# GpSimd takes the product of a screening step, VectorE the copy of the turned tokens, in a two-block transformer kernel

**Trace summary.** The page is one execution under the profiler, slowest core; times in us unless marked ns, Lnnn a source line. Parts: engine busy times, 40 slices in busy tenths (PEclk is TensorE's granted clock), DMA queues, the critical chain, the costliest instruction groups (busy, mean ns, idle before and its releaser), DMA issues. The chain is left out here.

```text
span 874.3 us, 11043 instructions; the slowest of 8 cores (867.4 to 874.3 us)
## 1 busy us (share of the span) xinstructions
PE 641.2 (73%) x3704; PEld 338.2 (39%) x3704; DVE 690.6 (79%) x1133; ACT 484.7 (55%) x681; POOL 297.0 (34%) x252
## 2 busy tenths in 40 slices
PE   2788988999999734655666652993539926999995
PEld 1333343434444322222232231642417723665653
DVE  1698999998888959999999993676447463888886
ACT  2356665666666524968899983672235433444331
POOL 2537467576775558999100002000010200000000
PEclk9699999999999976999999995996859957999999
DMA  6930110000005043222000000001010003111102
GB/s 164 287 97 13 37 37 13 25 13 13 25 13 192 2 138 103 73 73 85 24 1 0 1 1 24 1 1 52 19 24 1 1 1 109 55 38 54 55 1 49
DMA packets 30928, 41.83 MB, mean 48 GB/s; under 512 B 4369, under 2 KB 25234, under 8 KB 30610
## 3 DMA queue, kind: packets, MB, share of 16 engines
q1 hardware_dynamic: 30674, 40.54, 15.3%
q0 software_dynamic: 192, 0.52, 0.2%
HBM read 26.37 MB, written 14.68 MB: 47 GB/s over the span
## 5 line engine op out<-in xcount | busy, mean ns | idle before, releaser
L1572 PE MATMUL psum<-w_gu,ffn_in_h 128*128 128x512 f16 x384 | 97.3, 392 | 62.0 <-ACT ffn_in_h L1658 44.6
L1668 ACT ACTIVATE ffn_x<-psum 128x1536 f16<-128x1536 f32 x64 | 93.9, 1468 | 25.2 <-DVE ffn_in_fold L1805 22.6
L2293 PE MATMUL psum<-res,moe_w 128*128 128x512 f16 x408 | 95.7, 386 | 16.4 <-DVE moe_w L2343 16.4
L1043 DVE SCALAR_TENSOR_TENSOR wide<-wide 128x1024 f32<-128x1024 f32 x64 | 94.8, 1482 | 2.2
L1572 PEld LDWEIGHTS psum<-w_gu,ffn_in_h 128*128 128x128 f16 x384 | 33.2, 100 | 117.7 <-ACT ffn_in_h L1658 52.2
L1492 POOL TENSOR_SCALAR res<-res,rstd,shift 128x256 f32<-128x256 f32 x64 | 77.8, 1230 | 0.2 <-DVE shift L210 0.2
L801 PE MATMUL psum<-front_wo,wide 128*128 128x256 f32 x256 | 63.8, 392 | 11.2 <-ACT wide L921 10.7
L947 ACT ACTIVATE wide<-wide 128x1024 f32<-128x1024 f32 x64 | 65.4, 1057 | 7.6 <-DVE wide L1043 7.2
L727 POOL TENSOR_TENSOR res<-res,front_y 128x512 f32<-128x512 f32 x32 | 42.7, 1333 | 79.3 <-ACT front_y L933 79.3
L720 POOL TENSOR_SCALAR wide<-res,rstd,shift 128x256 f32<-128x256 f32 x64 | 52.8, 834 | 47.1 <-DVE shift L561 47.1
L790 PE MATMUL psum<-wide,front_wq 128*128 128x512 f32 x128 | 66.7, 646 | 1.3 <-ACT wide L921 0.8
(11 more groups left out here) (300 smaller groups left out, 1268.6 us busy)
## 6 DMA issues: line engine op xcount, KB each, us to landing
res<-x SPq DMA_DIRECT2D x16, 512.0 KB, 10.4
h_spill<-res SPq DMA_DIRECT2D x32, 256.0 KB, 2.3
moe_raw<-expert_cols SPq DMA_DIRECT2D x17, 384.0 KB, 3.1
wide<-mask0T SPq DMA_DIRECT2D x22, 128.0 KB, 2.7
k_spill<-keys SPq DMA_DIRECT2D x1, 2048.0 KB, 7.0
v_spill<-values SPq DMA_DIRECT2D x1, 2048.0 KB, 13.5
front_mask<-mask0T SPq DMA_DIRECT2D x10, 128.0 KB, 2.7
front_ctx_t<-ctx_T SPq DMA_DIRECT2D x1, 1024.0 KB, 8.2
```

Of the source, the lines that this page charges most:

```text
L1043: nc.vector.scalar_tensor_tensor(t, t, 0.0, t, ALU.is_equal, ALU.subtract).then_inc(s["filled"], 1)
L1572: last = nc.tensor.matmul(g.psum[:, 3 * j + b, :], h16[:, n % 2, k, j, :], w_gu[:, 0, k, S * b:S * (b + 1)], start=(k == 0), stop=(k == KC ...
L1668: nc.scalar.activation(x[:, n % 2, j, GATE:UP + 1, :].rearrange("p m n -> p (m n)"), banks, ACT.Abs, scale=1.0 / WS)
L2293: last = nc.tensor.matmul(g.psum[:, 2 * (u % 2) + q, :], w[:, x % WBUF, a, at:at + INTER], h_t[:, b, k, c * S:(c + 1) * S], start=(k == 0 ...
```

**Starting point.**

- time, median of 3 runs: 875.1 us (874.16 to 875.39)
- profiled execution, its own time: 876.05 us
- span of its slowest core (core 4): 874.3 us
- spans of the eight cores: 867.4 to 874.3 us
- mean granted TensorE clock, median of either die: 0.912 and 0.909
- busy over the span: TensorE, VectorE, ScalarE, GpSimd: 641.2, 690.6, 484.7, 297.0 us
- busy in 440 to 480 us (40 us): TensorE, VectorE, ScalarE, GpSimd: 26.60, 40.00, 35.94, 0.00 us
- granted clock in that stretch: 1.00

**Reference program.**

```python
def act_qdq(x):
    qmax = 2.0 ** (ACT_BITS - 1) - 1.0
    scale = jnp.maximum(jnp.max(jnp.abs(x)) / qmax, 1e-12)      # one scale for the whole tensor
    return jnp.clip(jnp.round(x / scale), -qmax - 1.0, qmax) * scale

def _L0_ffn_ref(x, w_gate, w_up, w_down):                        # x: 16 x 512 tokens of 256, weights 768 x 256
    x = act_qdq(x)
    up = act_qdq(x @ lpbq_dequant(w_up).T)
    gate = act_qdq(x @ lpbq_dequant(w_gate).T)
    sig = fixed_qdq_u16(jax.nn.sigmoid(gate))
    gate = act_qdq(gate * sig)
    o = act_qdq(gate * up)
    return o @ lpbq_dequant(w_down).T

x = x + _L0_ffn_ref(_layernorm(x, axis=-1), ...)
```

**Modification.** The product of gated and up goes from VectorE to GpSimd, where product n-8 stands ahead of the layer norm of step n, and the last eight follow it. The copy of the turned tokens from PSUM goes from ScalarE to VectorE, where the copy for step n+1 takes the place in iteration n that the product of step n had. Buffers and other instructions stay as they are.

```diff
@@ gpsimd
+                def multiply(n):
+                    pool.wait_ge(s["silu"], STEP * (n + 1))
+                    nc.gpsimd.tensor_tensor(x[:, n % 2, :, PROD], x[:, n % 2, :, GATED], x[:, n % 2, :, UP], ALU.mult).then_inc(s["prod"], 1)
+
                 for n in range(8, STEPS):
+                    multiply(n - 8)
                     apply(n)
                     if n in (12, 16, 20):
                         t = (n - 12) // 4
                         pool.wait_ge(s["w_hi"], t + 1)
                         nc.gpsimd.tensor_tensor(w_parts[:, t, 1], ratio[:, t], w_parts[:, t, 0], ALU.subtract).then_inc(s["w_lo"], 1)
+                for n in range(STEPS - 8, STEPS):
+                    multiply(n)
@@ scalar
-                def halve(n):
-                    act.wait_ge(s["h_t"], n + 1)
-                    if n >= 2:
-                        act.wait_ge(s["product"], STEP * (n - 1))
-                    nc.scalar.copy(h16[:, n % 2].rearrange("p k j q -> p (k j q)"), g.psum[:, 6 + n % 2, :]).then_inc(s["h16"], 1)
-
-                halve(0)
                 for n in range(STEPS):
...
-                        if j == 0 and n + 1 < STEPS:
-                            halve(n + 1)
@@ vector
-                def multiply(n):
-                    dve.wait_ge(s["silu"], STEP * (n + 1))
-                    nc.vector.tensor_tensor(x[:, n % 2, :, PROD], x[:, n % 2, :, GATED], x[:, n % 2, :, UP], ALU.mult).then_inc(s["prod"], 1)
+                def halve(n):
+                    dve.wait_ge(s["h_t"], n + 1)
+                    if n >= 2:
+                        dve.wait_ge(s["product"], STEP * (n - 1))
+                    nc.vector.tensor_copy(h16[:, n % 2].rearrange("p k j q -> p (k j q)"), g.psum[:, 6 + n % 2, :]).then_inc(s["h16"], 1)
...
+                halve(0)
                 for n in range(STEPS + 1):
                     if n < STEPS:
                         h_peak(n)
-                        multiply(n)
+                    if n + 1 < STEPS:
+                        halve(n + 1)
                     if n:
                         dve.wait_ge(s["fold2"], n)
...
                     if n < STEPS:
                         dve.wait_ge(s["prod"], n + 1)
...
                         fold(n, 1)
```

**Forecast.** A two-step loop of waits, 13.7 us, was to set the pace: 31 steps of 6.8 us, about 5 for subtractions and 3 for the last product gave 50 us more, shaded to 47: 922 us, range 898 to 944.

**Outcome.** New time over old: 1.098, so slower.

The changed kernel takes 960.39 us (959.67 to 960.98) against 874.63 us for the kernel before, ratio 1.098 (95% interval 1.096 to 1.100): 86 us slower, 38 us more than predicted and outside the range.

A forecast was written before the change was run, and what follows sets the result against it.

The forecast's parts named there:

- a loop of waits: Screening: silu, GpSimd's product, fold 1 to peak, next copy, six matmuls, activations, silu; 13.7 us per two steps; slower 95%.
- 3.1 us for a product on GpSimd: Product in the loop: length taken from GpSimd's nearest old row, 1,536 elements of a partition.
- the start: Screening's beginning: first copy stands behind VectorE's weight work, so the first silu pair ends near 356 us.
- the first six matmuls at 1.5 us: TensorE's part of the loop, between copy and activations: 1.5 us, taken from the old rows.
- the forecast loop: Screening's loop over two steps: 13.7 us, 6.8 a step, with ScalarE and VectorE both waiting in it.
- 24 x 6.8 + 5 = 168 us: First 24 steps: 6.8 us each, plus about 5 us for three GpSimd subtractions that delay products.
- the last eight steps like the others: End of the screening: the same 6.8 us a step, as all 31 steps were counted alike.
- The shading: Sum cut from 50 to 47 us more: GpSimd maybe faster on half-precision inputs, early steps slower than 5.2 us before.
- the end at 523 us: Last fold 1 of the kernel before, against which the forecast set its own near 575 us.
- the collision: GpSimd's product slowed by VectorE's traffic to 4.6 us: 0.75 us more a step, for 945 us.

**Why the prediction was right in its direction and wrong in its size.**

**Right: the change is clearly slower, through a loop of waits.** The prediction said that VectorE's instruction order would tie the product on GpSimd to the next copy, through fold 1, and the copy to the product two steps on, through matmuls and activations. The trace shows the ring with these members: TensorE waits 118 us for the copy, ScalarE 127 us for the matmuls, GpSimd 69 us for ScalarE and VectorE 65 us for GpSimd. The screening's step went from 5.5 to 8.0 us (folds 1 from 360.0 to 609.0 us, 31 intervals), which is 79 of the 86 us; the other 6 are the first fold 1, which comes that much later than before. That the place of the copy matters was shown with no product on GpSimd at all: with only the copy moved to VectorE the kernel took 919.2 us, and 898.9 us when the same copy stood ahead of fold 1.

**Right: 3.1 us for a product on GpSimd.** Measured 3.08 us at the least and 3.18 in the mean, against 0.95 us on VectorE.

**Right: the start.** The first silu pair, whose matmuls wait for the first copy behind VectorE's work on the weights, was forecast to end near 356 us; the first product on GpSimd starts at 356.9.

**Wrong, the main term: the first six matmuls at 1.5 us.** The prediction took TensorE's time from the old trace, where the granted clock was 1.00. The six took 2.8 us instead. In the changed kernel TensorE waits for mostly 5.0 to 6.8 us in every second step, and its matmuls then follow each other at 0.43 us, not 0.25: the lower of its two levels, 1.2 GHz instead of 2.4. Copy to activations is 3.5 us instead of 2.1, and a pair of steps takes 15.1 us, not 13.7. With TensorE kept busier by turning the tokens five times, two cores ran at a granted clock of 1.00 from 470 to 520 us, and there the pair took 14.0 us, 0.3 from the forecast loop at the clock that it assumed. In part that is luck: GpSimd was then full (busy for 19.84 of 20 us), as its product and the norm, delayed by the folds, need 6.9 us a step or 13.9 a pair, a second limit that the prediction did not add up. Over the first 24 steps the real steps take 187.4 us, 19 more than the forecast of 24 x 6.8 + 5 = 168 us; twelve pairs at 1.4 us are 17 of them. The clock is a part of the loss and not its main cause: at 14.0 us a pair is still 3.6 us above the 10.4 of the kernel before (5.2 us a step).

**Wrong: the last eight steps like the others.** The prediction let folds keep their old lengths. When GpSimd had only products left, the product of the next step started while folds 4 and 2 of the one before were due, and they took 4.10 us together instead of 1.23, on the path to the next copy. The seven last intervals are 61.6 us, 14 more than the forecast of 7 x 6.8. Each pair is 4.0 us longer than forecast: 2.9 us are this stall and the rest the slower matmuls. The stall hangs on the timing: in the kernel that turned the tokens five times, two cores took 13.8 us for the same two steps at a granted clock of 1.00, with no stall. These 19 and 14 us, and the 3 us by which the prediction had shaded its sum, make 36 of the 38 us that it was short. The shading had no ground: the product was no faster for its half-precision inputs (3.08 us), and the slow early steps of the kernel before were already in the end at 523 us that the sum was set against.

**Missed altogether: VectorE and GpSimd hold each other up.** The prediction named the collision only for the product's length, which stayed near 3.1 us; it hit the folds and the norm. A fold that starts within a product ends only after it plus nearly its own length: 2.32 us for 0.54, 4.33 for 1.75. The other way round, the norm's instructions take 1.9 us beside folds and 0.55 alone. VectorE's copy from PSUM and its reductions are not delayed: a copy wholly within a product took 0.68 us. The trace of the kernel before already had this, in the first product of the screening, which VectorE then did itself beside a subtraction of GpSimd:

```profile
349.89 3.10 POOL L1508 TENSOR_TENSOR wide<-wide 128x1536 f16<-128x1536 f32 x1
350.24 3.57 DVE L1810 TENSOR_TENSOR ffn_x<-ffn_x 128x1536 f16<-128x1536 f16 x1
```

It took 3.57 us instead of 0.95. The Trainium skill, page "SBUF — State Buffer", section "SBUF: two separate sides", says that VectorE and GpSimd share one pair of ports, that it is an exclusive lock for a whole instruction taken by whichever starts first, and that on VectorE's side it concerns instructions in a two-port mode, or with two SBUF inputs beside a GpSimd instruction that reads SBUF. This case's trace agrees in both directions: the folds, with two SBUF inputs, were held (4.33 us for 1.75) and held the norm (1.9 us for 0.55), and the copy from PSUM (0.68 us) was not. These rows do not show the two-port mode.

**The main cause.** The product on GpSimd: moved alone it took the kernel from 876.1 to 930.1 us, 54 us, while the whole change costs 86. It takes 3.1 us instead of 0.95, it fills GpSimd (6.9 us a step with the norm, which the folds stretch from 1.1 to 3.9 us), and while it runs no fold can. The copy on VectorE, alone, costs 43 us: 20 of them by its place behind the folds of the step before, where it makes TensorE wait 4.0 us in every second step and the matmuls behind the wait run slowly, and the other 23 by a first fold 1 that comes 10 us later (364.1 us for 353.8) and by steps of 5.9 us for 5.5, as VectorE, the fullest engine, has the copy's 0.6 us added. The two parts together cost less than their sum, 86 against 97 us. Reordering does not rescue the pair: with both parts and the copy ahead of the wait for the product the kernel still took 950.8 us, with VectorE blocked where it had waited. So the closed loop sets the pace of the changed kernel, but taking it away uncovers the collision, which is nearly as long: the order alone is not at fault.

**What stays open.** No run held the granted clock at 1.00 through the whole stage, so its price is an estimate from pairs on two cores: 12 x 1.1 = 13 us for the first 24 steps, and in the last eight up to 3.5 x 3.9 = 14 us (13.8 us a pair for 17.7), of which some part can be due to the extra turns. In the kernel with only the copy moved, the place of the copy and the slow matmuls were not parted either; by its rows the slow matmuls are 1.7 us of the 1.79 that VectorE waits in a pair. A product on GpSimd without any collision was not tried.

**What to carry to other kernels.**

- An engine's program order is a chain of waits. Before an instruction moves into another engine's queue, follow the wait that stands ahead of it there: the copy cost 43 us behind the folds and 23 us in front of fold 1.
- Moving work to GpSimd did not relieve VectorE here, as what stayed behind was half-precision tensor-by-tensor work in SBUF: the moved instruction took three times as long (3.1 us for 0.95) and blocked the folds as long as it ran, so little of VectorE's 0.95 us was won.
- A loop computed from old rows holds for the old clock only. If the change makes TensorE wait for several microseconds in each turn, compute the loop a second time with matmuls at the lower level (here 0.43 us for 0.25).
- Look in the old trace for the longest instance of each instruction, not only the median: VectorE's own product had one of 3.57 us for 0.95, and that was the collision that the change then met again and again.

**What the runs showed of the hardware that was not expected.**

- After waits of TensorE of 4.0 and 5.4 us the matmuls came 0.43 us apart, after waits of 2.1 us in the same kernel 0.25. The last wait alone does not tell which: with the copy ahead of the wait for the product they were slow after 2.3 and 2.6 us. The granted clock in the stage fell from 1.00 to between 0.71 and 0.86 in single stretches. With three turns of the tokens for one the clock stayed at 0.84; with five it was 1.00 from 470 to 520 us on cores 1 and 2, and 0.83 on core 6, which ran the same program.
- A product of GpSimd (3.08 us) holds a fold of VectorE that starts within it until it has ended, and the busy time counts the wait: VectorE read as 100% busy (60.00 of 60 us) in a kernel whose step was 7.7 us (folds 1 from 361.8 to 600.0 us) for 5.5 us before.
- Two ways of moving work, with 54 and 43 us of loss each, cost 86 together.
